# Two attention blocks on eight cores: work between the blocks reordered, and a combination moved from VectorE to GpSimd

## The edit

In the second block's start, unit 1's scores for maxima go behind those of unit 0 on TensorE, and VectorE reduces them in that order. Unit 1's key masks for three heads, and the masks of units 2 and 3, go to GpSimd's list ahead of unit 1 of the block; the first feed-forward's combination and update of batch 1 go from VectorE to GpSimd, on tiles of both token halves at once and with one factor less. Batch 1's x is turned in unit 1 rather than in unit 0, and some busy calls are left out or shortened.

```diff
--- before.py
+++ after.py
@@ -130,6 +130,8 @@
             "gen", "hi", "lo", "kmr", "kmr2",
 
             "mr", "mt", "mrow", "kept", "kept2", "pv",
+
+            "pool_step",
 
             "mx", "red", "st", "ex", "rec_step"):
         sem(name)
@@ -707,6 +709,7 @@
     ur, updated, twisted, offr, dstep = (by_batch(n) for n in ("u_ready", "updated", "twisted", "off_ready", "dve_step"))
     counts = S.setdefault("dve_step_counts", [0] * NB)
     rows = [slice(2 * b, 2 * b + 2) for b in range(NB)]
+    coupled = {}
 
 
 
@@ -880,6 +883,7 @@
         dve = nc.vector
         after(dve, tta, b, k + 1, 3)
         done(dve.tensor_scalar(ct[:, b, k, :], tht[:, b, k, :], S["ar3"][:], off[:, b:b + 1], ALU.mult, ALU.add), b)
+        coupled[b, k] = counts[b]
 
     def two_cycles(b):
 
@@ -931,6 +935,48 @@
             last = pool.tensor_scalar(dst[:, :, to * q:(to + 1) * q], src[:, :, from_ * q:(from_ + 1) * q], sign, None, ALU.mult)
         last.then_inc(twisted[b], 1)
 
+    def each(per_token):
+        return per_token.unsqueeze(2).broadcast_to([P, 2, D])
+
+    def pool_done(instruction):
+        S["pool_steps"] = S.get("pool_steps", 0) + 1
+        instruction.then_inc(S["pool_step"], 1)
+
+    def pool_all_done():
+        nc.gpsimd.wait_ge(S["pool_step"], S["pool_steps"])
+
+    def two_cycles_pool(b):
+
+        q = nc.gpsimd
+        c0, c1 = ct[:, b, 0, :], ct[:, b, 1, :]
+        n, tn, t, s = N[:, rows[b], :], tN[:, rows[b], :], tw[:, rows[b], :], base[:, rows[b], :]
+        q.wait_ge(dstep[b], coupled[b, 1])
+        q.tensor_tensor(beta[:, b, :], c0, c1, ALU.add)
+        pool_done(q.tensor_tensor(alpha[:, b, :], c0, c1, ALU.mult))
+        pool_all_done()
+        pool_done(q.tensor_scalar(alpha[:, b, :], alpha[:, b, :], -1.0, 1.0, ALU.mult, ALU.add))
+        pool_all_done()
+        q.tensor_tensor(t, tn, each(alpha[:, b, :]), ALU.mult)
+        q.tensor_tensor(s, n, each(alpha[:, b, :]), ALU.mult)
+        pool_done(q.tensor_tensor(n, n, each(beta[:, b, :]), ALU.mult))
+        pool_all_done()
+        q.tensor_tensor(t, t, n, ALU.subtract)
+        q.tensor_tensor(s, s, X[:, rows[b], :], ALU.add)
+        pool_done(q.tensor_tensor(tn, tn, each(beta[:, b, :]), ALU.mult))
+        pool_all_done()
+        pool_done(q.tensor_tensor(s, s, tn, ALU.add))
+
+    def update_pool(b):
+        q = nc.gpsimd
+        c, t = ct[:, b, 2, :], tw[:, rows[b], :]
+        after(q, tta, b, 3, 3)
+        pool_done(q.tensor_scalar(c, tht[:, b, 2, :], S["ar3"][:], off[:, b:b + 1], ALU.mult, ALU.add))
+        pool_all_done()
+        pool_done(q.tensor_tensor(t, t, each(c), ALU.mult))
+        pool_all_done()
+        q.tensor_tensor(X[:, rows[b], :], t, base[:, rows[b], :], ALU.add).then_inc(updated[b], 1)
+
+    step.two_cycles_pool, step.update_pool = two_cycles_pool, update_pool
     step.twist = twist
     step.updated = lambda eng, b: after(eng, updated, b, 1, 1)
     return step
@@ -1066,20 +1112,15 @@
             att.scores(B, 0, 0)
             att.make_qk(B, 2)
             att.scores(B, 0, 1)
-            att.scores_for_max(B, 1, 0)
-            att.scores_for_max(B, 1, 1)
+            busy(6, 2)
             att.scores(B, 0, 2)
-            att.turn_x(B + 1)
+            att.turn_max(B, 1)
             busy(6, 2)
-            att.scores_for_max(B, 1, 2)
+            att.make_qk(B, 3)
             att.scores(B, 0, 3)
-            busy(6, 3)
-            att.scores_for_max(B, 1, 3)
-            att.make_qk(B, 3)
-            att.turn_max(B, 1)
+            busy(6, 2)
             att.scores_for_max(B, 2, 0)
             att.scores_for_max(B, 2, 1)
-            busy(6, 2)
 
         def second_unit(B):
             pieces = att.piece_count(B)
@@ -1087,6 +1128,7 @@
             att.scores(B, 1, 1)
             if B >= NB:
                 att.scores_for_max(B, 2, 2)
+                att.turn_x(B + 1)
                 att.scores_for_max(B, 2, 3)
             att.scores(B, 1, 2)
             att.scores_for_max(B, 3, 0)
@@ -1180,8 +1222,12 @@
         ffs[0].layer4(1, 2)
         att.scores_for_max(NB, 0, 3)
         att.make_v(NB)
-        busy(2, 3)
+        att.scores_for_max(NB, 1, 0)
+        att.scores_for_max(NB, 1, 1)
+        att.scores_for_max(NB, 1, 2)
+        busy(2, 1)
         att.turn_max(NB, 0)
+        att.scores_for_max(NB, 1, 3)
         busy(2, 2)
         first_unit(NB)
         second_unit(NB)
@@ -1227,6 +1273,7 @@
                 att.mask_k_act(*n2)
             if p and u == 1:
                 att.mask_k_act(*n2)
+                att.copy_xh(B + 1)
             if u == 2:
                 high_parts(*inside)
             att.exponentials(B, g, 2)
@@ -1257,12 +1304,12 @@
         def first_unit(B):
             att.exponentials(B, 0, 0)
             high_parts(B, 2)
-            for i in range(1, HG):
-                att.exponentials(B, 0, i)
-            att.copy_xh(B + 1)
+            att.exponentials(B, 0, 1)
+            att.exponentials(B, 0, 2)
+            att.max_row(B, 1)
             att.mask_k_act(B, 2)
+            att.exponentials(B, 0, 3)
             high_parts(B, 3)
-            att.max_row(B, 1)
 
         def feed_forward(p):
             ff = ffs[p]
@@ -1315,10 +1362,10 @@
         att.high_parts(NB, 1, banks[1])
         ffs[0].gelu2(1, 2)
         ffs[0].gelu3(1, 2)
+        att.mask_k_act(NB, 1)
         ffs[0].tanh_tokens(1, 2)
         ffs[0].load_table(ACT.Exp)
         att.max_row(NB, 0)
-        att.mask_k_act(NB, 1)
         first_unit(NB)
         for u in range(1, UNITS):
             unit(1, u)
@@ -1454,31 +1501,26 @@
         att.low_parts(NB, 0, banks[0], (1,))
         att.mask_k_dve(NB, 0)
         att.low_parts(NB, 0, banks[0], (0,))
-        ffs[0].two_cycles(1)
+        att.low_parts(NB, 1, banks[1], (1,))
         att.maxima(NB, 0, 0)
-        ffs[0].combine(1, 0)
+        att.low_parts(NB, 1, banks[1], (0,))
         att.maxima(NB, 0, 1)
         att.maxima(NB, 0, 2)
-        ffs[0].combine(1, 1)
         att.maxima(NB, 0, 3)
         att.spread_maxima(NB, 0)
-        att.low_parts(NB, 1, banks[1])
-        ffs[0].token_coupling(1, 2)
-        ffs[0].update(1)
+        maxima(NB, 1)
+        att.copy_v_dve(NB)
+        att.low_parts(NB, 2)
         next_norm(0, 1)
         ln.moments(before_norm(1, 1), twice=True)
-        att.mask_k_dve(NB, 1)
-        att.copy_v_dve(NB)
+        att.maxima(NB, 2, 0)
         norm_before(1, 1)
-        att.maxima(NB, 1, 0)
-        att.low_parts(NB, 2)
-        att.maxima(NB, 1, 1)
-        att.maxima(NB, 1, 2)
+        att.low_parts(NB, 3)
+        att.maxima(NB, 2, 1)
+        att.maxima(NB, 2, 2)
         att.low_x(NB + 1)
-        att.maxima(NB, 1, 3)
-        att.spread_maxima(NB, 1)
-        att.low_parts(NB, 3)
-        maxima(NB, 2)
+        att.maxima(NB, 2, 3)
+        att.spread_maxima(NB, 2)
         for u in range(1, UNITS):
             unit(1, u)
         feed_forward(1)
@@ -1535,8 +1577,13 @@
         ln.root(after_norm(0, 1))
         ffs[0].twist(1)
         ln.root(before_norm(1, 0))
+        att.mask_k_pool(NB, 1)
+        ffs[0].two_cycles_pool(1)
+        ffs[0].update_pool(1)
+        att.mask_k_pool(NB, 2)
         ln.root(before_norm(1, 1))
-        for u in range(UNITS):
+        att.mask_k_pool(NB, 3)
+        for u in range(1, UNITS):
             unit(1, u)
         ln.root(after_norm(1, 1))
         ffs[1].twist(1)
```

## The program it belongs to

```python
x = x + attn_a(layernorm(x), w_qkv, w_out)          # causal
x = x + ffn(layernorm(x))
x = x + attn_b(layernorm(x), gamma, beta, W_qkv, b_qkv, W_proj, b_proj)   # not causal
x = x + ffn(layernorm(x))                            # same weights

# in ffn, d = 128:
gf = global_net(x.mean(axis=1, keepdims=True))       # 128 -> 64 -> 32 -> 1, gelu, sigmoid
out = x
for _ in range(3):
    tf = coupling_net(out)                           # 128 -> 128 -> 64 -> 32 -> 1, gelu, sigmoid
    coupling = 0.1 + adaptive_range * (0.7 * gf + 0.3 * tf - 0.5) * 2.0
    out = out + coupling * twist(out)                # twist permutes and signs the four quarters
```

## The kernel as it stood

| what | value |
|---|---|
| time, median of 3 runs | 159.38 us (159.19 to 159.56) |
| profiled execution's time, slowest core's span | 159.46 us, 157.7 us |
| TensorE busy | 140.0 us (89%) |
| VectorE busy | 110.3 us (70%) |
| ScalarE busy | 92.6 us (59%) |
| GpSimd busy | 47.6 us (30%) |
| chain that ended last | PE 60%, DVE 23%, ACT 8%, issue 4%, POOL 2% |
| 77.4 to 85.0 us | PE 5.31, DVE 7.19, ACT 4.30, POOL 0.00 us busy; PE clock 0.96 |
| 85.0 to 94.5 us | PE 7.42, DVE 9.04, ACT 5.68, POOL 2.20 us busy; PE clock 0.85 |
| 94.5 to 100.3 us | PE 5.78, DVE 3.93, ACT 2.33, POOL 1.46 us busy; PE clock 0.71 |
| 100.3 to 104.6 us | PE 4.30, DVE 3.39, ACT 3.53, POOL 1.46 us busy; PE clock 1.00 |

### One profiled run, no edit

The page is one execution under the profiler, slowest core; times in us unless marked ns, Lnnn a source line. Parts: engine busy times, 40 slices in busy tenths (PEclk is TensorE's granted clock), DMA queues, the critical chain, the costliest instruction groups (busy, mean ns, idle before and its releaser), DMA issues.

```text
span 157.7 us, 2774 instructions; the slowest of 8 cores (156.2 to 157.7 us)
## 1 busy us (share of the span) xinstructions
PE 140.0 (89%) x960; PEld 87.1 (55%) x960; DVE 110.3 (70%) x310; ACT 92.6 (59%) x221; POOL 47.6 (30%) x89
## 2 busy tenths in 40 slices
PE   6898979999999798899994959999999898889980
PEld 2264747677566463564652735777777546456330
DVE  5699776757656338667899995887997514766592
ACT  7354775768856743452662652797884794345330
POOL 7214365565625911301000133141370310130000
PEclk9999999999999999999996895999999999999997
DMA  1820000000000000000000000000000000000101
GB/s 51 260 87 0 0 0 4 2 6 2 0 0 0 4 0 0 0 4 0 0 2 0 0 0 0 4 0 0 2 4 0 0 4 0 2 0 4 33 0 33
DMA packets 1822, 2.01 MB, mean 13 GB/s; under 512 B 144, under 2 KB 1424, under 8 KB 1808
## 3 DMA queue, kind: packets, MB, share of 16 engines
q1 hardware_dynamic: 1808, 1.83, 3.9%
HBM read 1.57 MB, written 0.26 MB: 12 GB/s over the span
## 4 chain that ended last, share of the span: by engine, by line
PE 60%; DVE 23%; ACT 8%; issue 4%; POOL 2%; DVEq 0%; POOLq 0%
PE ps L417 7%; PE ps L366 7%; PE ps L226 7%; PE ps L398 6%; DVE rmax L574 5%; PE ps L379 4%; ACT probs L499 3%; PE ps L740 2%; PE ps L395 2%; PE ps L784 2%; PE ps L770 2%; PE ps L776 2%; POOL rstd L260 2%; DVE qk L555 2%; DVE stats L242 2%
## 5 line engine op out<-in xcount | busy, mean ns | idle before, releaser
L499 ACT ACTIVATE probs<-ps 128x384 f32<-128x384 f32 (+1 forms) x64 | 33.4, 542 | 16.4 <-PE ps L398 8.3
L574 DVE TENSOR_REDUCE rmax<-ps 128x2 f32<-128x512 f32 (+1 forms) x56 | 36.5, 685 | 9.1 <-PE ps L370 4.7
L226 PE MATMUL ps<-zeros_h 128*128 128x512 bf16 x104 | 32.2, 417 | 1.4 <-POOL zeros_h L157 1.4
L651 POOL TENSOR_TENSOR km<-qk,const_in 96x512 fp32r<-96x512 f32 (+1 forms) x13 | 16.0, 1233 | 30.9 <-DVE qk L555 18.7
L366 PE MATMUL ps<-km,qk 96*128 96x512 f32 x56 | 23.1, 464 | 0.9 <-DVE rmax L574 0.3
L260 POOL TENSOR_TENSOR rstd<-veps,minus_half 128x2 f32<-128x2 f32 x8 | 5.7, 718 | 50.4 <-DVE veps L255 50.3
L417 PE MATMUL ps<-probs,vx 128*32 128x256 f32 (+1 forms) x256 | 17.8, 358 | 1.0 <-DVE probs L590 1.0
L398 PE MATMUL ps<-qk,km 128*128 128x256 f32 x64 | 14.3, 323 | 0.7 <-ACT probs L499 0.7
L226 PEld LDWEIGHTS ps<-zeros_h 128*128 128x128 bf16 x104 | 9.2, 107 | 10.1 <-issue 5.6
L379 PE MATMUL ps<-const_in,mw 128*32 128x128 f32 x64 | 10.8, 296 | 4.1 <-DVE mw L582 4.0
L398 PEld LDWEIGHTS ps<-qk,km 128*128 128x128 f32 x64 | 10.7, 200 | 6.2 <-issue 2.5
(11 more groups left out here) (132 smaller groups left out, 257.9 us busy)
## 6 DMA issues: line engine op xcount, KB each, us to landing
wf_in<-weights_f SPq DMA_DIRECT2D x1, 436.0 KB, 6.0
wb_in<-weights_b SPq DMA_DIRECT2D x1, 389.0 KB, 6.4
X<-x_in SPq DMA_DIRECT2D x2, 128.0 KB, 3.6
wa_in<-weights_a SPq DMA_DIRECT2D x1, 256.0 KB, 3.9
y_out<-X SPq DMA_DIRECT2D x2, 128.0 KB, 2.1
causal_in<-causal SPq DMA_DIRECT2D x1, 128.0 KB, 4.3
const_in<-const SPq DMA_DIRECT2D x1, 66.5 KB, 3.0
```

Of the source, the lines that this page charges most:

```text
L226: nc.tensor.matmul(S["ps"][0:rows, bank, :], S["zeros_h"][:, 0:rows], S["zeros_h"][:], start=True, stop=True)
L499: act.activation(probs[:, u % 2, i, 0:cols], ST[i % 2][:, 0:cols], ACT.Exp, scale=scale).then_inc(S["ex"], 1)
L574: dve.reduce_max(rmax[:, u % 2, t, heads], MX[n % 3][:, 0:cols].rearrange("p (i k) -> p i k", k=keys), AX).then_inc(S["red"], 1)
L651: pool.tensor_tensor(km[0:SL, g, 0:n, :], qk[0:SL, g, 1, :].bitcast(F32).unsqueeze(1).broadcast_to([SL, n, T]), S["const"]["head_rows"][0: ...
```

## Timing with the edit

Faster: a run takes 1.1% less time than it did.

| | before | changed |
|---|---|---|
| median of 14 runs each | 159.5 us (159.19 to 161.03) | 157.82 us (156.97 to 158.91) |
| ratio, 95% interval | | 0.9894 (0.9866 to 0.9922) |
| recorded execution: time, slowest core's span | 159.46 us, 157.7 us | 157.28 us, 155.6 us |
| spans of the eight cores | 156.2 to 157.7 us | 154.0 to 155.6 us |
| clock of the eight cores, mean over the span | 0.970 to 0.999 | 0.982 to 0.993 |

The kernel is 1.7 us faster by the medians. These are VectorE's maxima handed over (mw) on the slowest core of the changed kernel, from its timeline: start us, us, engine line op out<-in.

The account below looks back on a forecast made before the run. It took VectorE to set the pace before the change and GpSimd's chain after it; unit 2's turn at 96.5 instead of 100.34 us gave 3.8 us, carried to the end: 155.6 us, 8 times in 10 between 153.8 and 157.8 us.

Parts of the forecast that it names:

- unit 0's turn: TensorE turning unit 0's maxima in block two: some 1.5 us earlier, near 83.2 us.
- combination and update: Batch 1's, on GpSimd after unit 1's masks: nine 128x256 instructions at 0.73 us plus about 1 us, until 89 us.
- unit 2's masks: On GpSimd, directly behind the combination and update: done at 90.5 us.
- unit 2's turn: TensorE turning unit 2's maxima in block two: at 96.5 us against 100.34 us, 3.8 us gained.
- the 6 us from the masks to unit 2's turn: From 90.5 to 96.5 us: root, normalised x, turn_x, then VectorE's copy and low part of x before unit 2's last maximum.
- the row of 100.34 us: Profile row of unit 2's turn on TensorE before the change, from which the forecast 96.5 us was subtracted.
- carrying the difference to the end: After unit 2's turn TensorE is busy nearly all the time in unchanged order, so the 3.8 us should last.
- some clock regained by shorter idling: After unit 2's turn, TensorE's shorter idling would perhaps give back some clock; no size given.
- The way to the other side: GpSimd's chain half as slow again beside busy VectorE: unit 2's masks end at 95 us, whole 160.5 us; slower 0.06.

## Looking back

### Why the prediction was right in direction and wrong in size

It forecast 155.6 us, a gain of 3.8 us, from a row of the second block's unit 2: its maxima are turned on TensorE at 100.34 us before, and were to be turned at 96.5 us. The kernel went from 159.5 to 157.82 us.

- **The main cause of the measured gain** is that the new schedule ends TensorE's waits for VectorE, 2.14 us ahead of unit 0's turn and 1.85 us ahead of unit 1's: unit 1's maxima stood at 86.13 us instead of 94.30 us. At full clock this is worth 2.4 us: with the idle stretches of both kernels filled with matmuls on zeros, the kernel before took 158.57 us and the changed one 156.19 us. Cores that kept their clock in the unfilled kernels say nearly the same: 156.2 us before, 154.0 us after.

- **What came as forecast.** GpSimd was to be done with combination and update at 89 us and was at 88.95 us; unit 2's masks were to end at 90.5 us and did at 90.36 us; unit 2's turn was to come at 96.5 us and came at 96.42 us. Part of this is luck: GpSimd began on the combination 0.3 us later than forecast and needed 0.4 us less, and the 6 us from the masks to unit 2's turn were one figure without prices for its steps. Unit 0's turn came at 84.23 us and not at 83.2 us, which cost nothing: TensorE came to unit 2's scores before their masks were done and began them at 90.46 us, 0.1 us behind the masks.

- **The step that failed: subtracting this turn from the row of 100.34 us and carrying the difference to the end.** That row was of a core whose TensorE was granted half its clock (0.50, 1.2 GHz) from 95 to 98 us, behind an idle stretch of 1.85 us. The same kernel's cores with full clock turned unit 2 at 98.86 to 99.04 us. So about 1.4 us of the 3.8 us were clock, and 2.4 us the schedule's. Nor was the difference carried on: one turn later, at unit 3, 2.3 us of it were left (102.22 against 104.53 us), as the changed kernel's core now ran at half clock.

- **The clock was not given back.** The prediction thought of some clock regained by shorter idling. The changed kernel idles elsewhere: TensorE was busy for 3.24 of the 5 us from 90 to 95 us, with one wait of 1.19 us for GpSimd's masks of unit 3, and on seven of eight cores the clock fell to half between 94.4 and 96.5 us. Six matmuls on zeros in this stretch kept the clock at 1.00 on all cores from 84 to 125 us and took the time from 157.82 to 156.19 us. The kernel before lost 0.9 us to its clock by the same test (159.5 to 158.57 us; 1.1 us from the 159.71 us that it took beside that run). So by these medians the changed kernel loses 0.7 us more, which is what separates the 2.4 us at full clock from the 1.7 us measured. The Trainium skill, in "TensorE: Matmul & The Clock Gate", section "HAM oscillation — how this bites in real kernels", describes a kernel whose work starts cold each time TensorE has waited for a DMA. This case's trace agrees in that the clock stood at 0.50 to 0.57 behind waits for other engines, and differs in that one core of the changed kernel kept 1.00 behind the same wait of 1.19 us.

- **A part of these 0.7 us isn't the change's stretch.** Six of the 14 times lie at 158.35 to 158.91 us, the other eight at 156.97 to 157.87 us. In all six one core had a mean clock of 0.972. One such core was recorded: it lost its clock a first time from 56 to 62 us (0.72), in the first block's feed-forward, and a second time from 97 to 101 us (0.57). The other eight times have a median of 157.3 us. If all six are of this kind, 0.5 of the 0.7 us come with them, and filling was worth 1.1 us to the rest, about what it gave the kernel before. Of that kernel's 14 times only one, 161.03 us, lies so far out; why cores lose their clock early more often in the changed kernel is open.

- **Neither half of the change gains by itself.** With the move to GpSimd alone the kernel took 160.1 us, the same as before (ratio 1.0008, 0.9982 to 1.0034): its cores with the highest clock were 1.1 to 1.8 us faster, but TensorE still waited 1.85 us for unit 1's maxima, and the cores that lost their clock twice in the recorded execution ended after 158.1 to 158.4 us. With the new order and the combination back on VectorE it took 162.77 us, and VectorE waited 1.3 us for GpSimd in it. The order brings unit 1's scores early, the move gives VectorE the time to reduce them.

- **The way to the other side** that was named, GpSimd running half as slow again beside a busy VectorE, did not come: its 128x256 instructions took 0.61 to 0.73 us. It was VectorE that waited for GpSimd, as told below.

### What to carry to other kernels

Before a row of the slowest core is subtracted from, look at the granted clock of its stretch and at the same row on a core that kept full clock: what is left is the schedule's worth, and the rest can be lost again where the new schedule leaves TensorE idle. The time is that of the slowest of eight cores, so a loss of clock on some cores costs time in every execution, as in all 14 of the changed kernel; a few matmuls on zeros, most of them inside a wait of about a microsecond, were worth 1.1 to 1.6 us. Work moved to GpSimd ahead of a reordering, or the reordering without it, gained nothing: when two parts feed one another, price them together.

### What the runs showed of the hardware that was not expected

- Some VectorE instructions waited out a GpSimd instruction. An addition of two 128x2 operands took 0.15 us alone and 1.45 us when GpSimd had begun a 96x768 product 0.03 us earlier (80.37 to 81.83 us; the addition ended at 81.85 us). Three 96x256 key masks took 0.88 us alone and 2.18 us beside the combination, and in the changed kernel a 128x2 instruction (veps) took 0.61 us instead of 0.17 us and ended 0.03 us behind GpSimd's mask. VectorE's reductions of scores did not wait: four took 2.47 us beside the combination, and two 1.28 us in the kernel before with GpSimd idle. GpSimd's own 128x256 instructions kept 0.61 to 0.77 us. The Trainium skill, in "SBUF — State Buffer", section "Who interferes with whom", tells of a port pair that the two engines share as an exclusive lock, held for a whole instruction; the first of these numbers agrees with it to 0.02 us.
- Cores with the same program and nearly the same idling were treated differently: with 3.25 of 5 us busy one core kept 1.00, and with 3.24 us another fell to 0.52. The fall came 0.2 to 2.2 us behind the end of the wait of 1.19 us, so the wait to be filled need not be the one next to the slow matmuls.
